# New engine orders for a gated state-space layer, with the rows' expansion on GpSimd and the limits taken from PSUM

### Which function is being tuned?

```python
xr, gate = jnp.split(x @ W_in.T, 2, axis=-1)
xr = xr + t_emb[:, None, :]
xc = conv1d_depthwise_causal(xr, W_conv) + b_conv      # 4 taps, 1024 channels
xc = silu(xc)
mu = xc.mean(-1, keepdims=True); var = xc.var(-1, keepdims=True)
xn = (xc - mu) / jnp.sqrt(var + 1e-05) * ln_g + ln_b
Bm, Cm, dt = jnp.split(xn @ W_xproj.T, 3, axis=-1)      # 16 columns each
dt = jnp.tanh(dt @ W_dt.T + b_dt) * 0.01
A = -jnp.tanh(A_log)
Ad = 1.0 + dt * A
Bd = Bm * jnp.minimum(jnp.linalg.norm(xn, axis=-1, keepdims=True), 1.0)
def step(h, inputs):
    ad, bd, xt, ct = inputs
    h = jnp.clip(h * ad[:, :, None] + bd[:, :, None] * xt[:, None, :], -10.0, 10.0)
    return h, jnp.einsum('bd,bdh->bh', ct, h)
_, ys = jax.lax.scan(step, h0, ...)                     # 128 steps
y = ys.transpose(1, 0, 2) + D * xn
out = x + y * silu(gate) @ W_out.T
```

### What does the change do?

The lists of steps of TensorE, ScalarE, GpSimd and DVE are laid out in another order in every tile. `expand` moves from DVE to GpSimd for every tile but the first two, behind `skip_term` (D times x) and `norm` in tiles 1 to 12, and ahead of `skip_term` in tiles 13 and 14. The reciprocal of the decays' product is written to PSUM and copied to `ip` in SBUF; `limits` reads it from PSUM and moves from behind the last update of a tile to behind pair 5. The diff is cut to its core; the last tile's lists also shift by one block here and there.

```diff
@@ -794,25 +780,23 @@
                 spread(T, 1)
                 project_parts(U)
                 input_blocks(f, q, 0)
+                project_sum(U)
                 turn_yg(0, V)
                 turn_yg(1, V)
-                project_sum(U)
                 input_blocks(f, q, 1)
+                project_out_blocks(0, 1, V)
                 spread(T, 2)
+                project_out_blocks(1, 3, V)
                 contract(T, 0)
-                project_out(0, V)
-                project_out(1, V)
                 spread(T, 3)
                 input_blocks(f, q + 1, 0)
+                project_out_blocks(3, 4, V)
                 input_blocks(f, q + 1, 1)
                 spread(T, 4)
                 contract(T, 1)
-                project_out(2, V)
-                if T % 2 == 0:
-                    turn_coefs(U)
-                project_out(3, V)
-                if T % 2 == 1:
-                    turn_coefs(U)
+                project_out_blocks(4, 6, V)
+                turn_coefs(U)
+                project_out_blocks(6, KI, V)
                 spread(T, 5)
                 gate(0, 0, KD, T)
                 spread(T, 6)
@@ -830,22 +814,21 @@
                 spread(T, 1)
                 project_parts(U)
                 gate(0, 0, 1, T)
+                project_sum(U)
                 turn_yg(0, V)
                 spread(T, 2)
                 turn_yg(1, V)
-                project_sum(U)
                 gate(0, 1, 3, T)
                 contract(T, 0)
                 spread(T, 3)
-                gate(0, 3, KD, T)
-                project_out_blocks(0, 2, V)
+                project_out_blocks(0, 3, V)
                 spread(T, 4)
                 contract(T, 1)
-                project_out_blocks(2, 3, V)
                 spread(T, 5)
-                project_out_blocks(3, 4, V)
+                gate(0, 3, KD, T)
+                project_out_blocks(3, 5, V)
                 turn_coefs(U)
-                project_out_blocks(4, KI, V)
+                project_out_blocks(5, KI, V)
                 spread(T, 6)
                 contract(T, 2)
                 gate(1, 0, 1, T)
...
@@ -1105,28 +1087,29 @@
                 f, q = chunk_part(T)
                 copy_xc(0, U)
                 copy_xc(1, U)
+                scale_last(q, f)
                 copy_xp(U)
                 square_deviations(U)
-                scale_last(q, f)
                 copy_yg(0, V)
                 copy_yg(1, V)
                 normalise(U)
                 if T % 2 == 1:
                     silu_tile(T + 2)
                 scale_taps(q, f)
+                scale_last(q + 1, f)
+                square(U)
+                high_part(U)
+                decay_rows(U)
                 high_gate_x(T)
-                square(U)
-                scale_last(q + 1, f)
-                finish_rows(U)
-                high_part(U)
+                input_rows(U)
                 scale_taps(q + 1, f)
+                copy_out(V)
+                high_coefs(U)
+                silu_gate(0, T)
                 if T % 2 == 0 and SPLIT <= T // 2 + 2 < CHUNKS:
                     high_chunk(T // 2 + 2)
-                copy_out(V)
-                silu_gate(0, T)
                 if T <= KI // 2:
                     high_win(T - 1)
-                high_coefs(U)
                 copy_coefs(U)
                 if T % 2 == 0:
                     silu_tile(T + 2)
...
@@ -1214,6 +1198,16 @@
                 nc.gpsimd.tensor_tensor(xn[p][:], xn[p][:], grow[:], ALU.mult).then_inc(aff_step, 1)
                 pool.wait_ge(aff_step, U + 1)
                 nc.gpsimd.tensor_tensor(xn[p][:], xn[p][:], brow[:], ALU.add).then_inc(xn_done, 1)
+
+            def expand(U):
+
+                pool.wait_ge(rows_done, 2 * (U + 1))
+                pool.wait_ge(*read_out("sm", U - 1))
+                if U > QUIET:
+                    pool.wait_ge(conv_done, 4 * CHUNKS)
+                row = q48[:].rearrange("p (v d) -> p v d", v=3).unsqueeze(2).to_broadcast([P, 3, NB, DS])
+                places = msk.unsqueeze(2).unsqueeze(1).to_broadcast([P, 3, NB, DS])
+                nc.gpsimd.tensor_tensor(spread_rows(U).rearrange("p v (b d) -> p v b d", b=NB), row, places, ALU.mult).then_inc(x3_done, 1)
 
             def skip_term(U):
                 p = U % 2
@@ -1350,20 +1344,17 @@
                 apply_gate(V)
                 inverse_std(U)
                 affine(U)
+                skip_term(U)
                 norm(U)
-                skip_term(U)
+                expand(U)
                 low_gate_x(T)
                 convolve(q, f)
                 low_part(U)
-                if T % 2 == 1:
-                    add_residual(V)
-                    if T <= KI // 2:
-                        low_win(T - 1)
                 convolve(q + 1, f)
+                add_residual(V)
+                if T <= KI // 2:
+                    low_win(T - 1)
                 if T % 2 == 0:
-                    if T <= KI // 2:
-                        low_win(T - 1)
-                    add_residual(V)
                     if SPLIT <= T // 2 + 2 < CHUNKS:
                         low_chunk(T // 2 + 2)
             for T in range(QUIET, TILES - 1):
...
@@ -1395,19 +1387,12 @@
                 nc.vector.scalar_tensor_tensor(q48[:], wb[bank][:, P:P + NPROJ], rstd[:], s2, ALU.mult, ALU.add)\
                     .then_inc(bank_free[bank], 1)
...
@@ -1439,7 +1424,14 @@
                     nc.vector.tensor_tensor_scan(pp[p][:, g, :], ad[:, g * TS:(g + 1) * TS], zero[:], before, ALU.mult, ALU.add)\
                         .then_inc(coef_step, 1)
                 dve.wait_ge(coef_step, n0 + 5)
-                nc.vector.reciprocal(ip[:], pp[p][:].rearrange("p g t -> p (g t)")).then_inc(coef_step, 1)
+                nc.vector.reciprocal(grown_steps(U), pp[p][:].rearrange("p g t -> p (g t)")).then_inc(coef_step, 1)
+                dve.wait_ge(coef_step, n0 + 6)
+                nc.vector.tensor_copy(ip[:], grown_steps(U)).then_inc(coef_step, 1)
+
+            def grown_steps(U):
+
+                ps = first_small if U == 0 else wb[bank_use("sm", U)[0]]
+                return ps[:, 3 * P + ITEMS:3 * P + 2 * ITEMS]
 
             def output_coefs(U):
                 p = U % 2
...
@@ -1479,11 +1471,10 @@
                 nc.vector.tensor_tensor(x_lo[:, cols], xn[0][:, cols], xhi[:, cols].bitcast(F32), ALU.subtract).then_inc(lo_done, 1)
 
             def limits(U):
-                if U == 0:
-                    dve.wait_ge(coef_step, 6)
+                dve.wait_ge(coef_step, STEPS * U + 6)
                 p = U % 2
-                nc.vector.tensor_scalar(lim[p][:, 0, :], ip[:], CLIP, None, ALU.mult)
-                nc.vector.tensor_scalar(lim[p][:, 1, :], ip[:], -CLIP, None, ALU.mult).then_inc(coef_done, 1)
+                nc.vector.tensor_scalar(lim[p][:, 0, :], grown_steps(U), CLIP, None, ALU.mult)
+                nc.vector.tensor_scalar(lim[p][:, 1, :], grown_steps(U), -CLIP, None, ALU.mult).then_inc(coef_done, 1)
 
             def update(T, i):
                 u, s, g = i // SETS_G, i // NG % PAR, i % NG
...
@@ -1697,42 +1687,38 @@
                         read_y(V)
                     if m == 1:
                         low_yg(0, V)
+                        projections(U)
                         low_yg(1, V)
-                        projections(U)
-                    if m == 3:
-                        expand(U)
                     if m == 4:
                         decays(U)
+                        output_coefs(U)
                     if m == 5:
-                        output_coefs(U)
+                        limits(U)
                         input_coefs(U)
                     if m == 6:
                         low_coefs(U)
-                    if m == 7:
-                        limits(U)
             for T in range(QUIET, TILES):
                 U, V = T + 1, T - 1
                 prepare = U < TILES
                 for m in range(PAIRS):
-                    update(T, 2 * m)
-                    if m == 2:
+                    if m == 2 and not prepare:
                         low_yg(0, V)
                         low_yg(1, V)
+                    update(T, 2 * m)
+                    if m == 2 and prepare:
+                        low_yg(0, V)
+                        low_yg(1, V)
+                        projections(U)
                     update(T, 2 * m + 1)
                     if m == 0:
                         read_y(V)
-                    if m == 2 and prepare:
-                        projections(U)
-                    if m == 4 and prepare:
-                        expand(U)
                     if m == 5 and prepare:
                         decays(U)
                         output_coefs(U)
+                        limits(U)
                         input_coefs(U)
                     if m == 6 and prepare:
                         low_coefs(U)
-                    if m == 7 and prepare:
-                        limits(U)
```

(27 more changed lines are left out.)

### Where does the old version spend its time?

One profiled execution on the slowest core, in us unless ns is written; L12 is line 12 of the kernel. 1 busy time (PEld: TensorE's weight loads), 2 busy tenths in 40 slices (PEclk: granted clock), 3 DMA queues, 4 the chain that ended last, 5 costly groups with the idle time before them and its releaser, 6 DMA issues.

```text
span 610.0 us, 11108 instructions; the slowest of 8 cores (604.8 to 610.0 us)
## 1 busy us (share of the span) xinstructions
PE 574.2 (94%) x3672; PEld 358.6 (59%) x3672; DVE 480.7 (79%) x740; ACT 352.9 (58%) x853; POOL 426.1 (70%) x385
## 2 busy tenths in 40 slices
PE   5986799999999999999999999999999999999996
PEld 4863457566665756666565656656575665454545
DVE  2688697887869787786978798787878788999874
ACT  0455759485784858567494758658494757252301
POOL 2738497968788798858779597867879596646200
PEclk9988899999999999999999999999999999999999
DMA  7922321151322617345341624345261522122201
GB/s 200 291 85 77 118 99 44 67 190 56 134 69 97 203 69 235 114 137 174 110 151 71 223 94 143 137 144 164 71 202 68 159 74 99 50 74 85 74 16 52
DMA packets 38457, 71.98 MB, mean 118 GB/s; under 512 B 10096, under 2 KB 12016, under 8 KB 38400
## 3 DMA queue, kind: packets, MB, share of 16 engines
q1 hardware_dynamic: 38400, 71.28, 35.3%
HBM read 37.68 MB, written 8.39 MB: 76 GB/s over the span
## 4 chain that ended last, share of the span: by engine, by line
PE 67%; DVE 9%; issue 8%; ACT 7%; POOL 6%; DMA 1%; SPq 0%; DVEq 0%; ACTq 0%; POOLq 0%
PE py L675 16%; PE wb L715 12%; PE wb L616 9%; PE px L660 7%; PE wb L542 6%; DVE st L1504 6%; PE wb L545 5%; POOL dx L1256 4%; PE py L689 2%; ACT cf L1033 2%; ACT xn L947 2%; PE wb L589 1%; PE wb L645 1%; DMA win<-in_w_in 1%; PE px L572 1%
## 5 line engine op out<-in xcount | busy, mean ns | idle before, releaser
L1504 DVE CUSTOM_DVE_ANT_0 st<-px,st,lim 128x1024 f32<-128x1024 f32 x254 | 329.6, 1340 | 63.4 <-PE px L660 61.4
L675 PE MATMUL py<-st,lhc 128*32 128x512 f32 x1024 | 124.8, 605 | 3.3 <-issue 2.7
L1182 POOL TENSOR_TENSOR tap<-tap,later 128x512 f32<-128x512 f32 x78 | 94.1, 1206 | 4.1
L660 PE MATMUL px<-stack,cf 32*128 32x512 f32 x512 | 80.1, 495 | 10.9 <-DVE st L1504 10.0
L660 PEld LDWEIGHTS px<-stack,cf 32*128 32x128 f32 x512 | 32.4, 181 | 58.0 <-issue 30.4
L909 ACT ACTIVATE later<-wb,early_consts 128x256 f32<-128x256 f32 x156 | 64.3, 507 | 0.0
L1033 ACT ACTIVATE cf<-wb 64x512 fp32r<-64x512 f32 x64 | 38.0, 593 | 44.5 <-PE wb L645 43.3
L675 PEld LDWEIGHTS py<-st,lhc 128*32 128x32 f32 x1024 | 27.2, 110 | 58.5 <-issue 57.5
L616 PE MATMUL wb<-wg_hi,xg_hi 128*128 128x512 f32 x128 | 55.8, 436 | 2.5 <-ACT xn L988 1.5
L542 PE MATMUL wb<-chunk_high,ring 128*128 128x256 f32 x256 | 51.3, 289 | 0.0
L616 PE MATMUL wb<-wg_hi,xg_lo 128*128 128x512 f32 x128 | 50.7, 396 | 0.0
(11 more groups left out here) (187 smaller groups left out, 1145.2 us busy)
## 6 DMA issues: line engine op xcount, KB each, us to landing
stack<-xhi SPq DMA_DIRECT2D x256, 64.0 KB, 1.9
ring<-win_parts SPq DMA_DIRECT2D x32, 512.0 KB, 5.1
stack<-xn SPq DMA_DIRECT2D x224, 32.0 KB, 1.8
res<-in_xtok SPq DMA_DIRECT2D x16, 256.0 KB, 3.3
out<-res SPq DMA_DIRECT2D x15, 256.0 KB, 5.2
xt<-in_xT SPq DMA_DIRECT2D x7, 512.0 KB, 4.0
sg<-in_xgate SPq DMA_DIRECT2D x13, 256.0 KB, 3.5
st<-in_w_gate SPq DMA_DIRECT2D x4, 512.0 KB, 13.8
```

What stands on the lines that cost most here:

```text
L660: mm = nc.tensor.matmul(px[g][:, h * HALF:(h + 1) * HALF], cf[rows, u, s, :], stack[rows, u, s, :], start=True, stop=True, tile_position=( ...
L675: mm = nc.tensor.matmul(py[sg_ * QROWS:(sg_ + 1) * QROWS, h * HALF:(h + 1) * HALF], lhc[T % 2][:, sg_, u, :], state(u, s, g)[:, h * HALF:( ...
L1182: nc.gpsimd.tensor_tensor(acc, acc, later[q % 2][tap - 1][:, :, :, 0:n].rearrange("p k n x -> p (k n) x"), ALU.add)\
L1504: nc.vector._custom_dve(ADD_SAT, out=state(u, s, g), in0=px[g][:], in1=before, s0=lim[T % 2][:, 0, col:col + 1], s1=lim[T % 2][:, 1, col:c ...
```

### How fast was the old version?

| | before |
|---|---|
| median of 3 runs | 610.94 us |
| the profiled execution's own time | 611.94 us |
| span of its slowest core (core 6) | 610.0 us |
| spans of the eight cores | 604.8 to 610.0 us |
| granted clock of TensorE, mean | 0.985 to 0.992 |
| TensorE busy | 574.2 us (94%) |
| VectorE (DVE) busy | 480.7 us (79%) |
| GpSimd (POOL) busy | 426.1 us (70%) |
| ScalarE (ACT) busy | 352.9 us (58%) |
| share of TensorE in the chain that ended last | 67% |

### What did the forecast say?

TensorE was taken as the bound, with only its gaps to close: gains of 3, 3, 1 and 0.5 us, 7.5 in sum, less about 0.5 given back, so 611 - 7 = 604 us; range 597.5 to 611 in 8 of 10 cases.

### Faster or slower?

Change in run time: -1.3%.

The kernel after took 603.18 us (median of 8 runs, 602.3 to 604.15) against 611.13 us before (8 runs). The ratio is 0.9872, with a 95% interval of 0.9857 to 0.9886: 7.8 us less. Disturbed runs, such as one of 668.7 us before, are left out of every ratio here.

A forecast was written before the change was run, and what follows sets the result against it.

The forecast's parts named there:

- The transposes of the expanded rows (turn_coefs) ahead of two output blocks in odd tiles: Odd tiles: two output projection blocks behind turn_coefs hide DVE's decays; the gate then meets copy_out; net 0.5 us, six tiles, 3 us.
- The 0.8 us from which the 0.5 us came: Odd tiles, between the transposes' start and spread 6: some 0.8 us that the gate (3.0 us) and spread 5 (0.5 us) leave unfilled.
- The limits: Between a tile's last update and the next's first: 2.28 us once, usually 0.17; mid-tile from PSUM saves 1.5 us, two tiles, 3 us.
- TensorE's sum of the input projection (project_sum) ahead of the transposes of the gated output: These transposes wait 2.8 us in total for GpSimd; project_sum ahead of them fills about half: 1 us.
- The expansion on GpSimd: Leaving DVE (1.87 us), where DVE waits for TensorE anyway: 0.5 us, mostly in the last tiles, where DVE is busier.
- the way to the other side: Expansion waits on GpSimd behind D times x, turn_coefs 0.7 us late a tile, low_part and stack transfers slip: about 614 us.
- the sum: The gains of turn_coefs, limits, project_sum and expansion added to 7.5 us, before about 0.5 us given back.

### Why was the prediction right in the time and wrong in how it added up?

The time and the direction were right: 604 us forecast, 603.18 us measured. The bound was read rightly too: TensorE's matmuls stayed, and only its gaps were closed. Lengths of tiles below are medians of the eight cores; a tile is 8 of the 128 steps and takes some 34 us. Where a part was tried on its own, the change in us is from the ratio to the kernel before, timed beside it.

**The transposes of the expanded rows (turn_coefs) ahead of two output blocks in odd tiles, forecast 0.5 us in six tiles, 3 us.** The kind of gap was read rightly: TensorE waited behind these transposes for DVE's decays and update. Its size and number were not. The 0.8 us from which the 0.5 us came were counted from the start of the transposes, so they hold the 0.34 us that the transposes take themselves, and they were read from tile 7, an exception: before the change, TensorE's view of waits lists one of 0.7 us for DVE's update only in an odd tile that follows a tile with long limits, so in one or two tiles of a core and not in six. Moved alone in the kernel before, the step gained 0.9 us (from 0.1 us more to 1.8 us less), 0.3 us of it in tile 7; put back late in the kernel after, it cost 6.3 us, as the copy of the reciprocal and the output coefficients now stand in the same stretch.

**The limits, forecast 1.5 us in two tiles, 3 us.** One tile carried it: tile 6 fell from 36.14 to 33.99 us. What was missed is that the limits' new place has a price of its own. With this part alone in the kernel before, tile 6 fell to 34.17 us, but the odd tiles and tile 1 lost 3.2 us and the last tiles 0.85 us, as the copy of the reciprocal and the limits then stood between late transposes and the next updates, and TensorE waited 0.4 us for DVE in each odd tile from 3 to 11: the time rose by 1.7 us, to 613.86 us.

**TensorE's sum of the input projection (project_sum) ahead of the transposes of the gated output, forecast 1 us.** The direction was right: TensorE's wait for GpSimd fell from 2.8 to 2.2 us. The even tiles other than tile 6 gained 0.7 us in sum. No run moved this step alone.

**The expansion on GpSimd, forecast 0.5 us, mostly in the last tiles.** The place was right: tiles 13 and 14 gained 0.7 us in the two of them with the expansion moved alone, and 1.5 us by this move within the kernel after; put back on DVE there, the whole took 604.26 us, the same within the interval. But moved alone it made the kernel 2.1 us slower (613.38 us), close to the 614 us named as the way to the other side and by another route than the one given: not through late transposes, but because GpSimd's longer list pushed a 2.4 us subtraction onto the limits at the tile's end, which took 1.77 us in place of 0.16.

**The last tile, not in the sum.** Its new order gave 1.55 us (27.07 to 25.52 us), of which 1.3 us came with its own lists alone.

The step that failed is therefore the sum: it took the gains as independent and added them to 7.5 us. Alone on the kernel before, the four parts gave 0.9 and 1.2 us less (the transposes, the last tile) and 1.7 and 2.1 us more (the limits, the expansion), a net loss of 1.7 us; together they gave 1.8 us, and the remaining orders, of which the forecast counted one at 1 us, were worth 6.0 us. That the total came out within 1 us is in part luck: 1.55 us in the last tile, which the sum left out, made up for terms that were too large in the main loop.

**The main cause of the gain** is that in the main loop TensorE no longer meets short steps of the other engines in its path, above all DVE's coefficient work, and this took three moves at once. The limits left the tile's end (put back there, the kernel is 9.4 us slower than after the change and no faster than before it; 7.9 us of it is the place, and the source in PSUM 1.5 us or nothing). The transposes of the expanded rows went ahead of two output blocks in odd tiles (put back, 6.3 us slower). And the remaining orders changed (without them, 6.0 us slower). Each of the three is worth 6 us or more in the presence of the others, of a gain of 7.8 us. Of the remaining orders the traces show two waits that they shorten, by project_sum ahead (0.29 us a tile) and by ScalarE's order, which frees the transposes' bank in time (0.33 us a tile); no run took them apart, so that these two are the whole of it is not shown. The expansion's move, the most visible part of the change, carries nothing of the gain in the main loop; its 1.5 us in tiles 13 and 14 are seen in their lengths and not in the time of the runs.

### What carries over to other kernels?

Where one engine is packed at 94 to 96%, its gaps are set by how other engines' short steps line up, and the worth of one move depends on the others: try a move alone and also by putting it back in the finished kernel, since here the two ways gave 0.9 and 6.3 us for one move, and -1.7 and 9.4 us for another. Keep short DVE operations on SBUF away from a tile's end, where the next tile waits for them, and put them where DVE waits anyway; a hold by GpSimd there cost nothing in most tiles and 1.0 us in 10 of 88. Look at single cores too: the median of the cores hid those 10, and the slowest core sets the time. Before lengthening one engine's list, look at what its long instructions will then lie beside on the other engine.

### What did the runs show of the hardware?

A DVE `tensor_scalar` of 16 elements with source and destination in SBUF took 0.16 us alone and up to 2.42 us beside GpSimd, ending 0.02 to 0.04 us after GpSimd's instruction in three pairs (367.84 and 367.81 us, 158.15 and 158.13, 325.00 and 324.96). With its source in PSUM it took 0.16 to 0.17 us in all 16 tiles of the slowest core of the kernel after. DVE's reciprocal of the same size, also from SBUF to SBUF, was never held in the kernel before: 252 to 254 ns in 16 of 16 on its slowest core. The page VectorE: DVE Perf Modes of the Trainium skill, section "Mode 2×_2P", says that the mode that uses both ports needs its operands in SBUF; the PSUM rows agree with it.

The expansion of 384 elements, a multiplication of two SBUF operands, took 0.85 us on GpSimd, with 10 ns between shortest and longest, and 1.30 to 2.50 us (median 1.66) on DVE before. DVE spent most of that held: in the kernel before, all 120 expansions of this size on its eight cores ended 0.40 to 0.43 us after the end of a GpSimd instruction, and so did all 120 in the kernel after with the expansion back on DVE. The 0.41 us are an estimate, from these rows, of what DVE needs for it. One case of the kernel before, core 6: the GpSimd instruction ends at 319.82 us, and DVE's expansion, begun at 318.37 us, at 320.24 us.

```profile
317.43 2.39 POOL L1222 TENSOR_TENSOR dx<-xn,drow 128x1024 f32<-128x1024 f32 x1
```

After the change the last projection (48 matmuls) took 5.71 us on core 1 and 7.44 us on core 4 of the same execution. The windows of core 4, after the change (start:end, length, busy us of the five engines, granted clock, DMA share, GB/s):

```profile
592.00:594.00 2.00, 1.82 (x11) 1.62 (x9) 1.05 (x2) 0.60 (x1) 0.00 (x0) 0.66 0.45 129
594.00:596.00 2.00, 2.00 (x12) 2.00 (x11) 0.00 (x0) 0.00 (x0) 0.00 (x0) 0.50 0.01 2
596.00:598.00 2.00, 2.00 (x18) 2.00 (x18) 0.43 (x1) 0.00 (x0) 0.00 (x0) 0.99 0.00 0
```

The granted clock fell to 0.50, the lower of the two levels (1.2 GHz), after TensorE had been idle in pieces at the tail (0.98 us busy from 590 to 592 us), and was back at 0.99 2 us later. Core 1 was idle in pieces at the same place and kept 1.00, so the idle pieces alone don't tell which core falls. The tail from the last tile's sum to the end was 13.6 us or more on three cores after the change, and on one before; the others had 11.9 to 12.5 us. That is some 1.5 us on the slowest core, about as much as the last tile's new order gained there, and no run here tried what decides it.
